# GpSimd waits for the landing of each chunk of 16 FFN gathers before it issues the next chunk's

### What is the reference?

```python
h = (x_flat @ W_gat).reshape(M, HEADS, NUM_EXPERTS)          # 6250 nodes, 4 heads x 4
a_src = (h * att_src).sum(-1)
a_dst = (h * att_dst).sum(-1)
e = leaky_relu(a_src[src] + a_dst[dst], negative_slope=0.2)
e_max = segment_max(e, dst, num_segments=M)
ee = exp(e - e_max[dst])
denom = segment_sum(ee, dst, num_segments=M)
alpha = ee / (denom[dst] + 1e-16)
msg = h[src] * alpha[:, :, None]
agg = segment_sum(msg, dst, num_segments=M).reshape(M, HEADS * NUM_EXPERTS) + b_gat
...
for ei in range(NUM_EXPERTS):
    hh = gelu(x @ W1[ei] + b1[ei])
    out = out + g[..., None] * (hh @ W2[ei] + b2[ei])
```

### Which lines change?

After the 16 gathers of a chunk, GpSimd waits on the semaphore that counts their landings, with the same count on which VectorE waits for that chunk. The first graph attention uses the same gather helper, without the new wait.

```diff
--- before.py
+++ after.py
@@ -1226,6 +1226,9 @@
                         in_offset=bass.IndirectOffsetOnAxis(ap=idx[:, s, t:t + 1], axis=0),
                         bounds_check=bound, oob_is_err=False).then_inc(gathered[s], 16)
 
+            def pool_landed(pool, i, s):
+                pool.wait_ge(gathered[s], i * (16 * T) + 16 * T)
+
             def dve_start(dve):
                 for s in range(2):
                     dve.tensor_copy(idx[:, s, :], src[:, s * T:(s + 1) * T]).then_inc(idx_ready, 1)
@@ -1612,7 +1615,12 @@
             @block.gpsimd
             def _(pool):
                 bound = pool.to_reg(NPAD - 1)
-                in_pairs(pool, FFN.chunks, lambda c, i, s: edge.pool_gather(pool, bound, c, s))
+
+
+                def step(c, i, s):
+                    edge.pool_gather(pool, bound, c, s)
+                    edge.pool_landed(pool, i, s)
+                in_pairs(pool, FFN.chunks, step)
 
             @block.sync
             def _(sp):
```

### What does the profiler show before the change?

One profiled execution on the slowest core, in us unless ns is written; L12 is line 12 of the kernel. 1 busy time (PEld: TensorE's weight loads), 2 busy tenths in 40 slices (PEclk: granted clock), 3 DMA queues, 4 the chain that ended last, 5 costly groups with the idle time before them and its releaser, 6 DMA issues. The chain is left out here.

```text
span 5543.5 us, 51701 instructions
## 1 busy us (share of the span) xinstructions
PE 2285.5 (41%) x10126; PEld 1544.5 (28%) x10126; DVE 3244.0 (59%) x9708; ACT 1789.2 (32%) x3673; POOL 3513.6 (63%) x2896
## 2 busy tenths in 40 slices
PE   1765541333333333334333338304466666655000
PEld 1445421222222222222222224104244334433000
DVE  4776896777777777777777779463322222222127
ACT  0110111444454444444444456103222222222000
POOL 0005002888888888888888887563677777777760
PEclk9995675555555555555555556555788878887555
DMA  3223103444444443444444444212212222222144
GB/s 108 87 84 101 40 31 108 147 132 130 143 130 133 133 137 129 140 131 136 132 137 131 143 131 128 84 35 70 61 36 38 43 38 36 41 39 37 16 132 153
DMA packets 274448, 532.48 MB, mean 96 GB/s; under 512 B 82023, under 2 KB 186051, under 8 KB 266588
## 3 DMA queue, kind: packets, MB, share of 16 engines
q1 hardware_dynamic: 161952, 401.41, 20.7%
q0 software_dynamic: 105952, 123.06, 10.8%
q10 hardware_dynamic: 6364, 6.40, 0.3%
HBM read 341.46 MB, written 196.25 MB: 97 GB/s over the span
## 5 line engine op out<-in xcount | busy, mean ns | idle before, releaser
L1224 POOL DMA_INDIRECT stage_got<-gnn_rows,stage_idx x784 | 1258.2, 1605 | 241.7 <-issue 238.7
L1224 POOL DMA_INDIRECT stage_got<-ffn_rows,stage_idx x1024 | 1040.4, 1016 | 368.7 <-issue 324.4
L1081 POOL DMA_INDIRECT sorted_src<-stage_away_src,stage_away_at x768 | 853.2, 1111 | 237.8 <-issue 234.1
L1028 PE MATMUL stage_free<-stage_oh_hi,stage_oh_lo 128*128 128x64 bf16 x1024 | 238.9, 233 | 1572.4 <-ACT stage_sort_small L1037 1266.0
L1290 ACT ACTIVATE stage_rows<-stage_y 128x320 f32<-128x320 f32 (+1 forms) x120 | 439.8, 3665 | 495.0 <-DVE stage_y L1282 495.0
L1651 PE MATMUL stage_ph<-ffn_xt_all,stage_w 128*128 (+1 forms) x896 | 410.4, 618 | 439.3 <-ACT stage_hid L1684 410.4
L1028 PEld LDWEIGHTS stage_free<-stage_oh_hi,stage_oh_lo 128*128 128x128 bf16 x1024 | 107.3, 105 | 1695.8 <-ACT stage_sort_small L1037 1326.7
L1031 PE MATMUL stage_at<-stage_sort_small 128*128 128x64 f32 x2048 | 569.0, 426 | 0.0
L1031 PEld LDWEIGHTS stage_at<-stage_sort_small 128*128 128x128 f32 x2048 | 520.3, 312 | 0.6 <-issue 0.5
L1282 DVE TENSOR_TENSOR_SCAN stage_y<-stage_chunk_parts,stage_y 128x340 f32<-128x340 f32 (+1 forms) x120 | 520.3, 4336 | 0.0
L1272 DVE TENSOR_TENSOR stage_y<-stage_got,stage_chunk_parts 128x64 f32<-128x64 f32 (+1 forms) x480 | 434.0, 966 | 14.1 <-ACT stage_chunk_parts L1261 13.7
(11 more groups left out here) (448 smaller groups left out, 5099.1 us busy)
## 6 DMA issues: line engine op xcount, KB each, us to landing
state_gnn<-stage_rows SPq DMA_DIRECT2D x56, 1848.0 KB, 6.8
stage_row_d<-in_L_ffn_edge_index_dram SPq DMA_DIRECT2D x128, 512.0 KB, 4.5
stage_row_lo<-dst_lo SPq DMA_DIRECT2D x128, 512.0 KB, 5.6
y<-stage_yrow SPq DMA_DIRECT2D x28, 896.0 KB
tail_fin_y<-y SPq DMA_DIRECT2D x7, 3584.0 KB, 20.2
qkv<-project_kmax_parts SPq DMA_DIRECT2D x49, 384.0 KB
stage_got<-ffn_rows,stage_idx POOLq DMA_INDIRECT x1024, 2.4
mix_mix_parts<-qkv SPq DMA_DIRECT2D x7, 1792.0 KB, 7.3
```

The lines of the kernel that those rows point to most:

```text
L1028: pe.matmul(free[:, 0:HIS], oh_lo[:, s, j, :], oh_hi[:, s, j, :], start=False, stop=False, skip_group_check=True).then_inc(table_next, 1)
L1081: pool.indirect_dma_start(out=self.sorted_dram[:, :], out_offset=bass.IndirectOffsetOnAxis(ap=away_at[:, s, j:j + 1], axis=0), in_=away_sr ...
L1224: pool.indirect_dma_start(out=got[:, s, t, :], out_offset=None, in_=self.row_dram[g.name][:, :], in_offset=bass.IndirectOffsetOnAxis(ap=id ...
```

### How long did it take before?

| | before |
|---|---|
| time, median of 3 runs | 5540.65 us (5539.23 to 5544.76) |
| profiled execution: its own time / its span | 5545.2 us / 5543.5 us |
| GpSimd busy, whole span | 3513.6 us (63%) |
| VectorE busy, whole span | 3244.0 us (59%) |
| TensorE matmuls busy, whole span | 2285.5 us (41%) |
| ScalarE busy, whole span | 1789.2 us (32%) |
| first and last FFN gather start | 3900.9 and 5266.8 us |
| FFN gathers: count, issue to landing | 1024, 2.4 us (2.3 to 3.4) |

### What happened to the run time?

Change in run time: +2.3%.

| | before | after |
|---|---|---|
| time, median (runs) | 5542.02 us (8: 5539.23 to 5548.31) | 5670.13 us (8: 5668.89 to 5673.24) |
| ratio, 95% interval | | 1.0231, 1.022 to 1.0242 |
| span of the profiled execution | 5543.5 us | 5667.5 us |
| first and last FFN gather start | 3900.9 and 5266.8 us | 3900.4 and 5390.8 us |
| last minus first | 1365.9 us | 1490.4 us |

The kernel is slower by 128 us (2.3%). The stage of the FFN gathers alone grew by 1490.4 - 1365.9 = 124.5 us, and the span by 124.0 us: all of it lies in this stage, and what follows only starts later.

What follows compares the result with a forecast made beforehand. The prediction took GpSimd's nearly back-to-back issue of 1024 FFN gathers as the bound. It added 82 us for landings at 63 boundaries and 12 us for issue gaps, 94 us in all, giving 5635 us, range 5615 to 5662 us.

Steps and rivals of the forecast that it cites:

- GpSimd bounds the stage: FFN gathers, 3901 to 5267 us: GpSimd issues 1024 gathers nearly back to back, one per 1.30 us, while VectorE waits 492.6 us.
- nothing makes up for a stop: FFN gather stage: indices were copied a chunk earlier, other engines' waits absorb a chunk longer by 1.5 us; no time returns.
- the rival: FFN gathers issue faster with fewer outstanding: needs 0.08 of 1.30 us each, would end near 5541 us; chance called little.
- The latency of the landing: Chunk boundaries: GpSimd goes on 2.6 us after the last gather's start instead of 1.30; 1.3 us lost, 82 us at 63.
- The estimate of 0.1 to 0.3 us for each boundary: Chunk boundaries: the 0.30 us issue gap comes partly behind the wait instead of under the running gather; 6 to 19 us.

### Why the prediction had the direction and the mechanism right and the size too small

The prediction was 5635 us with a range of 5615 to 5662 us; measured were 5670.13 us, 8 us above the range.

**The main cause.** After the last of 16 gathers GpSimd now stands still until it has landed and GpSimd has started up again: the next gather starts 3.48 us after it in the mean instead of 1.30 us. The 2.18 us more at each of 63 boundaries are 138 us; less 13 us from gathers that were delayed less often, they make the 124.5 us by which the stage grew. It was shown from four sides: with the wait asked one chunk later the kernel took 5544.77 us, the same as before (5543.99 us beside it); with the last gather left out of the wait it took 5590.67 us; with the wait once per chunk as changed 5670.13 us; with a second wait in each chunk 5797.12 us.

**GpSimd bounds the stage, and nothing makes up for a stop.** The first half was right, the second nearly: 13 of the 138 us came back (see the rival below). The last gather starts 124.5 us later relative to the first, and the span is 124.0 us longer. VectorE waits 127.5 us more for landings.

**The latency of the landing, 2.6 - 1.30 = 1.3 us at each boundary, 82 us.** Right. In the trace after, VectorE goes on 2.58 us after the last gather's start where it waits for the landing. When GpSimd waited for all but the last gather, so for a landing that comes one gather (1.30 us) earlier, 1.27 us for each boundary and 79.5 us of the time went away. The Trainium skill ("DMA: Bandwidth & Descriptors", section "Anatomy of one DMA — SWDGE (gpsimd) path") puts a fixed cost of about 2 us on such a DMA, most of it the confirmation of the last write. The traces show 2.4 us from issue to landing in the median for 128 rows of 80 bytes, 0.4 us above that figure; no run here splits it.

**The estimate of 0.1 to 0.3 us for each boundary for what comes behind the wait: this step failed.** It was 0.90 us: 2.18 us less the 1.28 us of the landing. Measured parts, over 63 boundaries: 0.24 us for the loop's end and the wait for indices (moving the wait behind both brought the mean from 3.48 to 3.24 us and the time to 5658.55 us); 0.07 us for one increment of a semaphore (five instead of one: 3.53 against 3.24 us); 0.6 us for the stop and the start of the gather. That makes 0.9 x 63 = 57 us where 12 us were put in; these 45 us, less the 13 us that came back, are 32 of the 35 us that the forecast missed. The records of GpSimd's sequencer (the part that reads its instructions) in the trace after give the same by another cut: of the 3.48 us, 2.47 us pass from the last gather's start until the sequencer goes on, 0.25 us in the mean until its increment has ended (0.09 within a pass, 0.41 across its end), and 0.76 us from there to the start of the next gather. The prediction thought only of the 0.30 us gap between gathers and took all else to be hidden. While gathers run back to back it is, because the sequencer runs far ahead. Before the change its increment for the next chunk ended 12.4 to 16.2 us before that chunk's first gather started, with 9 to 11 gathers handed on and not yet started; with a wait that was already fulfilled it was the same. The stop uses up this lead and uncovers all of it. The trace of the kernel before had the number, at the stage's first gather, which waits for the first of VectorE's two copies of indices, with one increment behind the wait (timeline of the kernel before):

```profile
3899.82 0.25 DVE L1231 COPY stage_idx<-setup_src_ffn 128x16 int32<-128x16 int32 x2 [0.73 <-PEq L138]
...
3900.89 1.05 POOL L1224 DMA_INDIRECT stage_got<-ffn_rows,stage_idx  x1 [42.09 <-DVE stage_idx L1231]
```

Both copies had ended at 3900.07, and the gather started 0.82 us after that, so at least 0.8 us after its release. Had this stood in the sum in place of 0.1 to 0.3 us, it would have read 63 x (1.3 + 0.8) = 132 us.

**The rival, gathers that run faster with fewer in flight.** Rejected for the most part, rightly, but GpSimd's busy time did fall by 15 us (1016 to 1001 ns for a gather), for another reason. Timeline of the kernel before, one gather that took 1.61 us instead of 1.00 us:

```profile
5206.46 1.00 POOL L1224 DMA_INDIRECT stage_got<-ffn_rows,stage_idx  x1 [0.30 <-issue]
...
5207.72 0.86 DVE L1282 TENSOR_TENSOR_SCAN stage_y<-stage_chunk_parts,stage_y 128x340 f32<-128x340 f32 x1
5207.77 1.61 POOL L1224 DMA_INDIRECT stage_got<-ffn_rows,stage_idx  x1 [0.30 <-issue]
```

It starts inside VectorE's scan. All 33 gathers of over 1.2 us before, and all 9 after, start inside a scan. The stop moved the gathers against VectorE's work: before, 52 gathers start inside a scan, 40 of them in its first 0.6 us; after, 46 do, only 14 of them in its first 0.6 us. Those that start later in it take 1.0 us.

### What carries over to other kernels?

A wait for a DMA's landing on the engine that issues the DMAs costs the landing and, behind it, everything that this engine normally does in the shadow of its running work. Price such a stop by what the same engine takes from a releaser to its next instruction elsewhere in the trace, not by the gap between instructions that run back to back. If the engine must be held back, ask for an older landing (a chunk earlier it was free, one gather earlier it saved 1.27 of 2.18 us; an estimate from these figures is that two gathers earlier would be free too, as 3.48 - 2 x 1.30 = 0.9 us is less than 1.30 us, but it was not run), and put loop ends and other waits ahead of it.

### What did the runs show of the hardware that was not expected?

- GpSimd starts a gather 0.66 us later than VectorE starts its operation on the same landing, even with only one increment behind the wait; a loop's end adds 0.32 us, a fulfilled wait 0.09 us, an increment 0.07 us. Its sequencer goes on 0.02 us after the landing, but the gather starts 0.76 us after the last increment, in every run that stops it. Without a stop none of these shows: before the change the sequencer runs 9 to 11 gathers ahead at a chunk's increment.
- A gather that starts early in VectorE's scan (0.86 us, both inputs in SBUF) ends about 1.66 us after the scan's start, whether it began 0.05 us into it (1.61 us), 0.38 us (1.28 us) or 0.57 us (1.09 us). It looks held until the scan ends, with 0.8 us of work left; no run isolated this. One gather, in the trace after, began 0.01 us into a scan and took 0.99 us. The Trainium skill ("SBUF — State Buffer", section "Who interferes with whom") says that a VectorE instruction with two SBUF inputs contends with a GpSimd instruction that reads SBUF. These rows agree, if a gather reads its indices there at such a moment, which no run shows. So do the 53 gathers that before the change began inside one of VectorE's bias additions, with one input in PSUM and 0.42 us long: none took over 1.00 us.
- At every seventh chunk, the second gather starts 2.9 to 3.2 us after the first instead of 1.30 us, nine times in the stage, before and after the change alike. With the last gather of each chunk on a semaphore of its own it was every sixth chunk, ten times, and 2.8 us. The cause stays open.
